# Local attention: the scores of two heads issued in turns on the two row halves of TensorE, heads taken in pairs, one operand copy per pair

## The chip, the cores and the metric

One core of one Trainium2 chip runs the whole program. The metric is the device time of one execution, in microseconds (us). TensorE is called PE here, its loading of the stationary operand PEld, VectorE DVE, ScalarE ACT, GpSimd POOL, and SyncE, which issues the DMAs, SP.

## The reference

Eight sequences of 256 tokens with 128 features go through a chain of layers (linear attention, mixtures of experts, latent attention, two layers of local attention with their feed-forward parts, second-order attention, a ternary feed-forward part and others). The change touches the local attention (two layers, 8 heads of 64 features, a window of 64). Cut to what matters:

```python
q = l2norm(q) * qs
k = l2norm(k) * ksc
q, k = rotary_xpos(q, k)
...
sim = jnp.einsum('bhwid,bhwjd->bhwij', bq, bk)      # scores, over the 64 features of a head
mask = (i < j) | (i > j + WINDOW) | (j == -1)
sim = jnp.where(mask, -jnp.finfo(sim.dtype).max, sim)
attn = jax.nn.softmax(sim, axis=-1)
out = jnp.einsum('bhwij,bhwjd->bhwid', attn, bv)
```

In the kernel a sequence of 256 tokens is two blocks of 128 queries: the first attends to 128 keys, the second to 256, and the band is put in by the mask. So one head of one sequence has 384 columns of scores, 128 of block 0 and 256 of block 1.

## The kernel before

**Streams, turns, stages.** The eight sequences are taken two at a time, as two streams, in four turns. Each engine has one program for each stage, written as a generator that yields due times. The function `weave` builds an engine's queue from it: it always takes the stream whose next step is due first, stream 0 at a tie, and the two streams have the same due times (LAG is 0). So an engine's queue is fixed at build time, and each engine works through its own strictly in order; between engines there are semaphores only. A step is everything between two yields, and its instructions stand together in the queue. `l3a` is the attention of a local-attention layer; it runs twice a turn, so there are eight stretches in which both streams go through it.

**Tiles.** Each stream has four banks `P[s][0..3]` of 512 float32 columns, which PE writes. Scores of an even head go to bank 0, of an odd one to bank 1; the turned exponentials go back to the same bank; the values are summed in bank 2 (heads 0 to 3) and bank 3 (heads 4 to 7); the transposed operands of a pair of heads are made in bank 3. `l3_sm`, `l3_pT` (in `scr`) have two slots each, for even and odd heads.

**A head, engine by engine.** One pair of heads has its 128 features of q and of k side by side. `l3_pair` (PE, L743) makes four transposes, 2 of q and 2 of k, into bank 3. `l3_keep_pair` (ACT, L1261 to L1263) copies them with three instructions: the even head's q into the upper 64 rows of one part of `qTm`, the odd head's q into the lower 64 rows of another part, and k whole into `l3_kT`. The other rows of `qTm` are zero; DVE clears it once at the start of the program (L1499). `l3_scores` (PE, called L523 in the profile, the line of the helper `mm`) multiplies over all 128 rows, of which 64 are zero: one product of 128 columns and one of 256, each of which the profile shows as two records. `l3_mask` (DVE, L1749) adds the band and finds the bound for the exponent, in two instructions; `l3_exp` (ACT, L1271) takes the two exponentials with their sums; `l3_turn` (PE, L761) transposes the three 128-column blocks; `l3_keep_pT` (DVE, L1755) copies them out; `l3_values` (PE, L523, 64 columns) multiplies with v, in three products of two records. After heads 3 and 7 `l3_divide` (DVE, L1762, L1765) divides by the sums, `l3_o_turn` (PE, L782) turns the result, and ACT copies it for the output product.

**Waits.** Scores of head h wait for the pair's copy (`l3_te`) and, from head 2 on, for the copy of the turned block of head h-2 (`l3_pte`), since they go to the same bank. The pair transposes wait for the copy of the pair before (`l3_te`). ACT's pair copy waits for the transposes (`l3_tp`), and for pairs 2 and 3 for the last scores that read the same slot (`l3_s`).

**Order.** In PE's queue, step h of a stream is: scores of h, turn of h-1, values of h-2, and in steps 1, 2 and 4 the transposes of pairs 1, 2 and 3. In ACT's queue, step h is exp of h and after h = 1, 2, 4 the copy of a pair. In DVE's, step h is mask of h, copy of the turned block of h-1, and at h = 6 the first division. Each step of stream 0 is followed by the same step of stream 1.

```python
for h in range(LH + 2):
    yield L3_HEADS + 3 * h
    if h < LH:
        l3_scores(s, L, h)
    if 0 < h <= LH:
        l3_turn(s, L, h - 1)
    if h > 1:
        l3_values(s, L, h - 2)
    if h in L3_PAIR:
        l3_pair(s, L, L3_PAIR[h])
```

Of the kernel before, what the change touches and what calls it, by code (L numbers as in the profile page):

```python
# [27 lines left out]
SEQ = 256  # L28
# [9 lines left out]

LH, LD, HID, WIN = 8, 64, 341, 64
FT = [128, 128, 85]  # L40
L3_PAIR = {1: 1, 2: 2, 4: 3}

H2, DH2 = 8, 16

H3, DH3 = 16, 64
# [207 lines left out]
def build(nc, x_in, small_in, l1_in, l3_in, l5_in, l7_in, const_in, constr_in, out):  # L253
    with ExitStack() as ctx:
        def sb(name, shape, dt=F32):
            return ctx.enter_context(nc.sbuf_tensor(name, shape, dt))
# [39 lines left out]
        res = [sb(f"res{s}", [128, 2, D]) for s in S2]  # L296
        xT = [sb(f"xT{s}", [128, SEQ]) for s in S2]
        shT = [sb(f"shT{s}", [128, SEQ]) for s in S2]
        qTm = [sb(f"qTm{s}", [128, 2, 2, SEQ]) for s in S2]
        stats = [sb(f"stats{s}", [128, 2, 6]) for s in S2]  # L300
        mv = [sb(f"mv{s}", [128, 2, 2]) for s in S2]
        ve = [sb(f"ve{s}", [128, 2]) for s in S2]
# [7 lines left out]
        def view(s, at, *dims):  # L310
            n = int(np.prod(dims))
            ap = scr[s][:, at:at + n]
            if len(dims) == 2:
                return ap.rearrange("p (a b) -> p a b", a=dims[0])
            if len(dims) == 3:
                return ap.rearrange("p (a b c) -> p a b c", a=dims[0], b=dims[1])
            return ap
# [39 lines left out]

        l3_a = [[view(s, a, 512) for a in (5120, 3072)] for s in S2]
        l3_b, l3_bq = [view(s, 5632, 512) for s in S2], [view(s, 3584, 512) for s in S2]
        l3_kT = [view(s, 3072, 2, 256) for s in S2]  # L360
        l3_sm, l3_pT = [view(s, 3584, 2, 384) for s in S2], [view(s, 4352, 2, 384) for s in S2]
        l3_o_tok, l3_oT = [view(s, 0, 2, 512) for s in S2], [view(s, 1024, 4, 256) for s in S2]
        l3_hn, l3_hnT = [view(s, 3072, 2, 128) for s in S2], [view(s, 3328, 256) for s in S2]
# [46 lines left out]
            (("l3_qkv", 6), ("l3_sqd", 2), ("l3_ss", 2), ("l3_rn", 3), ("l3_qnd", 2), ("l3_ad", 1), ("l3_rot", 3),  # L410
             ("l3_qin", 2), ("l3_len", 3), ("l3_qsq", 2), ("l3_rotq", 1)))
        l3_vin, l3_tp, l3_te = signal("l3_vin", 4), signal("l3_tp", 8), signal("l3_te", 8)
        l3_s, l3_smd, l3_e, l3_pt, l3_pte = (signal(n, 16) for n in
            ("l3_s", "l3_smd", "l3_e", "l3_pt", "l3_pte"))
        l3_o, l3_on, l3_otp, l3_ot = (signal(n, 4) for n in ("l3_o", "l3_on", "l3_otp", "l3_ot"))
        l3_y, l3_hs, l3_hnd, l3_hnp, l3_hnTd, l3_y2, l3_xbd = (signal(n, 2) for n in
            ("l3_y", "l3_hs", "l3_hnd", "l3_hnp", "l3_hnTd", "l3_y2", "l3_xbd"))
# [97 lines left out]
        def _(pe):  # L515
# [6 lines left out]
            def mm(out_, lhsT, rhs, start=True, stop=True):  # L522
                return pe.matmul(out_, lhsT, rhs, start=start, stop=stop)  # L523
# [220 lines left out]
                                           l3_tok[s][:, k, t, 128 * p:128 * p + 128], ident)  # L744
                ins.then_inc(l3_tp[s], 1)

            def l3_scores(s, L, h):
                pe.wait_ge(l3_te[s], l3_te.at(turn[s], 4 * L + h // 2))
                if h == 0:
                    pe.wait_ge(l3_vin[s], l3_vin.at(turn[s], 2 * L + 1))  # L750
                if h > 1:
                    pe.wait_ge(l3_pte[s], l3_pte.at(turn[s], 8 * L + h - 2))
                q, k, o = qTm[s][:, h // 2 % 2, h % 2, :], l3_kT[s][:, h // 2 % 2, :], P[s][h % 2]
                mm(o[:, 0:128], q[:, 0:128], k[:, 0:128])
                mm(o[:, 128:384], q[:, 128:256], k).then_inc(l3_s[s], 1)

            def l3_turn(s, L, h):

# [281 lines left out]
            def pe_l3a(s, L):  # L1040
                yield 0
                transpose_x(s, 3 + 2 * L)
                yield 1
                transposed(s, 3 + 2 * L)
                for n in range(4):
                    l3_project(s, L, n)
                yield 8
                l3_project_v(s, L)
                yield L3_HEADS - 1
                l3_pair(s, L, 0)  # L1050
                for h in range(LH + 2):
                    yield L3_HEADS + 3 * h
                    if h < LH:
                        l3_scores(s, L, h)
                    if 0 < h <= LH:
                        l3_turn(s, L, h - 1)
                    if h > 1:
                        l3_values(s, L, h - 2)
                    if h in L3_PAIR:
                        l3_pair(s, L, L3_PAIR[h])  # L1060
                    if h == 7:
                        l3_o_turn(s, L, 0)
                yield L3_HEADS + 3 * LH + 5
                l3_o_turn(s, L, 1)
                yield L3_HEADS + 3 * LH + 6
                l3_out(s, L)
# [90 lines left out]
        def _(act):  # L1157
# [99 lines left out]
            def l3_keep_pair(s, L, p):  # L1257
                act.wait_ge(l3_tp[s], l3_tp.at(turn[s], 4 * L + p))
                if p > 1:
                    act.wait_ge(l3_s[s], l3_s.at(turn[s], 8 * L + 2 * p - 3))  # L1260
                nc.scalar.copy(qTm[s][0:64, p % 2, 0, :], P[s][3][0:64, 0:256])  # L1261
                nc.scalar.copy(qTm[s][64:128, p % 2, 1, :], P[s][3][64:128, 0:256])
                nc.scalar.copy(l3_kT[s][:, p % 2, :], P[s][3][:, 256:512]).then_inc(l3_te[s], 1)  # L1263

            def l3_exp(s, L, h):

# [138 lines left out]
            def act_l3a(s, L):  # L1405
                yield 0
                keep_shifted(s, 3 + 2 * L)
                yield 2
                l3_square(s, L, 0)
                l3_keep_q(s, L, 0)  # L1410
                yield 3
                l3_square(s, L, 1)
                l3_square_q(s, L, 0)
                yield 9
                l3_keep_q(s, L, 1)
                yield 10
                l3_square_q(s, L, 1)
                yield 10.5
                l3_keep_v(s, L)
                yield L3_HEADS - 1  # L1420
                l3_keep_pair(s, L, 0)
                for h in range(LH):
                    yield L3_HEADS + 3 * h
                    l3_exp(s, L, h)
                    if h in L3_PAIR:
                        l3_keep_pair(s, L, L3_PAIR[h])
                for g in range(2):
                    yield L3_HEADS + 3 * LH + 5 * g
                    l3_keep_oT(s, L, g)
# [64 lines left out]
        def _(dve):  # L1494
# [1 line left out]
            dve.wait_ge(s_const, 16)  # L1496
            dve.wait_ge(s_first, 16)
            for s in S2:
                v.memset(qTm[s][:, :, :, :], 0.0)  # L1499
                ins = v.memset(shT[s][64:128, 0:1], 0.0)  # L1500
            ins.then_inc(s_zd, 1)

# [237 lines left out]

            def l3_mask(s, L, h):

                dve.wait_ge(l3_s[s], l3_s.at(turn[s], 8 * L + h))
                if h == 0:
                    dve.wait_ge(l3_rn[s], l3_rn.at(turn[s], 3 * L + 2))
                a = 96 + 2 * (h % 2)
                settle(dve)
                for t, (lo, hi) in enumerate(((0, 128), (128, 384))):
                    ins = v.tensor_tensor_reduce(l3_sm[s][:, h % 2, lo:hi], P[s][h % 2][:, lo:hi], C("band", lo, hi),  # L1749
                                                 inverses(s, t, 0)[:, h:h + 1], 3.0e38, ALU.add, ALU.min, tiny[s][:, a + t:a + t + 1])  # L1750
                ins.then_inc(l3_smd[s], 1)
# [257 lines left out]
            def dve_l3a(s, L):  # L2009
# [17 lines left out]
                l3_cosines(s, L, 1)  # L2027
                yield 13
                l3_rotated(s, L, 3)
                for h in range(LH + 1):  # L2030
                    yield L3_HEADS + 3 * h
                    if h < LH:
                        l3_mask(s, L, h)
                    if h:
                        l3_keep_pT(s, L, h - 1)
                    if h == 6:
                        l3_divide(s, L, 0)
                yield L3_HEADS + 3 * LH + 4
                l3_divide(s, L, 1)
                yield L3_HEADS + 3 * LH + 8  # L2040
# [303 lines left out]
```

## Time and profile before

| | |
|---|---|
| median of 3 runs | 2146.6 us (2145.1 to 2147.09) |
| the profiled execution | 2146.59 us, span 2144.8 us |
| PE busy | 1739.7 us, 81% |
| PEld busy | 1437.3 us, 67% |
| DVE busy | 1121.4 us, 52% |
| ACT busy | 934.8 us, 44% |
| POOL busy | 302.0 us, 14% |
| mean granted clock of PE | 0.876 |

The span runs from the first to the last instruction. Busy is the time in which at least one instruction of the engine is recorded. Matmuls are pipelined, so a record of PE lasts longer than the distance to the next one; what a group costs PE is the distance between starts, which the chain shows. PEclk is the granted share of TensorE's full 2.4 GHz.

### The profile page before, as it was taken

The numbers are of one execution on the slowest core, as the hardware profiler recorded it, in microseconds if no ns is written. First come the engines' busy times: TensorE is split into PE (matmuls) and PEld (weight loads), VectorE is DVE, ScalarE is ACT, GpSimd is POOL, SyncE is SP. The second block draws the span as 40 slices with busy tenths as digits, with TensorE's granted clock in tenths as the row PEclk, the third lists the DMA queues.
The fourth block names the chain that finished last, engine by engine and source line by source line (L and its number), as shares of the span: only waits on it lengthen the run. The fifth ranks groups of instructions, "written<-read, shape, count | busy, mean of one in ns | idle before, by whom it ended". The sixth has DMA issues, their size and how long they took to land.

```text
span 2144.8 us, 31155 instructions
## 1 busy us (share of the span) xinstructions
PE 1739.7 (81%) x11536; PEld 1437.3 (67%) x11536; DVE 1121.4 (52%) x3260; ACT 934.8 (44%) x2592; POOL 302.0 (14%) x295
## 2 busy tenths in 40 slices
PE   5986977989798697797978968778897896877888
PEld 5864756768686475575867746657686774665768
DVE  4466573155446657325545565732554557663255
ACT  1263564353216456435322545642532255564353
POOL 0004041000000413100000041310000004221000
PEclk9997988989798898798979889879897988987989
DMA  6100001010110000101011000010101100001000
GB/s 252 52 4 1 1 1 67 1 79 1 70 55 1 1 1 1 67 1 79 1 70 55 1 1 1 1 67 1 79 1 70 55 1 1 1 1 67 1 1 6
DMA packets 7382, 65.15 MB, mean 30 GB/s; under 512 B 576, under 2 KB 4672, under 8 KB 4800
## 3 DMA queue, kind: packets, MB, share of 16 engines
q1 hardware_dynamic: 7232, 63.17, 7.5%
q8 instruction: 92, 1.51, 0.3%
q14 instruction: 58, 0.48, 0.1%
HBM read 62.12 MB, written 1.05 MB: 29 GB/s over the span
## 4 chain that ended last, share of the span: by engine, by line
PE 67%; DVE 21%; ACT 6%; issue 3%; POOL 1%; DMA 1%; DVEq 0%; SPq 0%; POOLq 0%; ACTq 0%
PE P L523 62%; DVE scr L453 3%; DVE tiny L1667 2%; PE P L761 2%; ACT scr L1309 1%; DVE stats L1520 1%; DVE x L1532 1%; DVE scr L1732 1%; POOL rstd L2125 1%; PE P L743 1%; PE P L535 1%; ACT opr L1208 1%; DVE scr L1739 1%; DVE scr L1717 1%; DVE tiny L1698 1%
## 5 line engine op out<-in xcount | busy, mean ns | idle before, releaser
L2125 POOL TENSOR_TENSOR rstd<-ve,const 128x2 f32<-128x2 f32 x80 | 56.8, 709 | 1427.5 <-DVE ve L1526 1417.9
L523 PE MATMUL P<-scr 128*32 128x256 f32 (+4 forms) x2112 | 217.8, 347 | 16.6 <-ACT scr L1309 8.2
L523 PE MATMUL P<-opr 128*128 128x256 f32 (+1 forms) x896 | 188.8, 327 | 42.6 <-ACT opr L1215 29.7
L523 PEld LDWEIGHTS P<-opr 128*128 128x128 f32 x896 | 154.1, 222 | 70.0 <-issue 56.7
L523 PEld LDWEIGHTS P<-scr 128*128 128x128 f32 (+2 forms) x2112 | 162.2, 156 | 55.0 <-issue 13.1
L523 PE MATMUL P<-xT,region_a 128*128 128x256 f32 x640 | 162.7, 405 | 0.0
L535 PE MATMUL P<-const,x 128*128 128x128 f32 x160 | 41.1, 348 | 126.9 <-DVE x L1532 79.8
L1749 DVE CUSTOM_DVE_ANT_0 scr<-P,const,tiny 128x128 f32<-128x128 f32 (+1 forms) x256 | 96.4, 415 | 85.4 <-PE P L523 84.7
L523 PEld LDWEIGHTS P<-region_a,scr 128*128 128x128 f32 x1152 | 138.7, 192 | 3.3
L523 PE MATMUL P<-xT,region_b 128*128 128x256 f32 x576 | 140.6, 400 | 0.0
L523 PE MATMUL P<-region_a,scr 128*128 128x128 f32 x1152 | 139.6, 275 | 0.0
L523 PEld LDWEIGHTS P<-xT,region_a 128*128 128x128 f32 x640 | 126.0, 205 | 16.8
L1271 ACT ACTIVATE scr<-scr,tiny 128x128 f32<-128x128 f32 (+1 forms) x256 | 114.3, 448 | 52.4 <-DVE tiny L1749 50.5
L523 PE MATMUL P<-region_b,shT 128*128 128x512 f32 x192 | 104.5, 689 | 32.2 <-DVE scr L1717 23.1
L523 PE MATMUL P<-opr,constr 128*128 128x256 f32 x512 | 108.4, 305 | 21.3 <-DVE scr L1658 20.7
L523 PE MATMUL P<-scr,qTm 128*128 128x128 f32 (+1 forms) x512 | 117.8, 364 | 8.4 <-ACT scr L1263 8.4
L523 PEld LDWEIGHTS P<-region_b,scr 128*128 128x128 f32 (+1 forms) x1024 | 121.8, 191 | 3.6 <-issue 0.9
L523 PE MATMUL P<-region_b,scr 128*128 128x128 f32 (+1 forms) x1024 | 123.9, 276 | 0.2
L523 PEld LDWEIGHTS P<-xT,region_b 128*128 128x128 f32 x576 | 113.3, 202 | 15.1
L2139 POOL TENSOR_TENSOR tiny<-tiny,const 128x8 f32<-128x8 f32 (+1 forms) x48 | 107.9, 2258 | 89.2 <-DVE tiny L1704 89.2
L1181 ACT ACTIVATE scr<-P,small 128x256 f32<-128x256 f32 x128 | 53.8, 471 | 149.1 <-PE P L523 148.5
L535 PEld LDWEIGHTS P<-const,x 128*128 128x128 f32 x160 | 19.2, 162 | 143.4 <-DVE x L1532 79.1
(196 smaller groups left out, 3370.7 us busy)
## 6 DMA issues: line engine op xcount, KB each, us to landing
region_a<-in_l SPq DMA_DIRECT2D x4, 4096.0 KB, 12.2
region_b<-in_l SPq DMA_DIRECT2D x4, 3456.0 KB, 11.0
region_b<-in_l SPq DMA_DIRECT2D x4, 3114.0 KB, 11.1
region_a<-in_l SPq DMA_DIRECT2D x4, 2816.0 KB, 9.8
small<-in_small SPq DMA_DIRECT2D x1, 2588.0 KB, 23.7
const<-in_const SPq DMA_DIRECT2D x1, 1304.5 KB, 6.6
region_b<-in_constr SPq DMA_DIRECT2D x1, 1280.0 KB, 9.3
x<-in_x SPq DMA_DIRECT2D x8, 128.0 KB, 2.2
```

Source lines behind the costliest of these rows:

```text
L453: ins = engine.tensor_tensor(b[:, :, k, :], q[:, :, 1 - k, :], sin, ALU.mult)
L523: return pe.matmul(out_, lhsT, rhs, start=start, stop=stop)
L535: ins = pe.transpose(P[s][0][:, 128 * t:128 * t + 128], src[s][:, t, :], ident)
L743: ins = pe.transpose(P[s][3][:, 256 * k + 128 * t:256 * k + 128 * t + 128], l3_tok[s][:, k, t, 128 * p:128 * p + 128], ident)
L761: ins = pe.transpose(P[s][h % 2][:, 128 * b:128 * b + 128], l3_sm[s][:, h % 2, 128 * b:128 * b + 128], ident)
L1181: ins = nc.scalar.activation(ex_h[s][:, e % 2, f, :], P[s][2 * e % 3][:, 256 * f:256 * f + 256], ACT.Relu, bias=W("l1_b1", 4 * e + f, 4 * ...
L1208: nc.scalar.mul(qmask[s][i], f32(qst[s]), C(name, i, i + 1)).then_inc(done[s], 1)
L1271: ins = nc.scalar.activation(b, b, ACT.Exp, scale=-1.0, bias=tiny[s][:, a + t:a + t + 1], accum_out=tiny[s][:, 128 + 8 * t + h:129 + 8 * t ...
L1667: v.tensor_reduce(m_tok[s][:, :, j], P[s][0][:, :].rearrange("p (t k) -> p t k", t=2), X, ALU.max).then_inc(l2_su[s], 1)
L1749: ins = v.tensor_tensor_reduce(l3_sm[s][:, h % 2, lo:hi], P[s][h % 2][:, lo:hi], C("band", lo, hi), inverses(s, t, 0)[:, h:h + 1], 3.0e38, ...
L2125: g.tensor_tensor(rstd[s][:, :], ve[s][:, :], C("mhalf", 0, 2), ALU.pow).then_inc(rstd_ready[s], 1)
L2139: g.tensor_tensor(tiny[s][:, 32 + a:32 + b], tiny[s][:, a:b], C("mhalf", 0, b - a), ALU.pow).then_inc(l3_rn[s], 1)
```

## The change

q and k of a pair are kept together in one tile `qkT` (rows: the 128 features of the pair; then slot, q or k, token), with a single ACT copy of 128x512. A head's scores now multiply over its own 64 rows alone, upper half for the even head, lower half for the odd one. PE issues them for the pair together, in turns: 128 columns of the even head, 128 of the odd, 256 of the even, 256 of the odd, with one semaphore count for the pair. The clearing of `qTm` is gone. The order of the stage is written out anew on PE, ACT and DVE, by rounds of one pair. PE: pairs 0 and 1 transposed ahead; in round p scores of pair p, then the values of both heads of pair p-1, then the transposes of pair p+1 (p = 1, 2) or the output turn (p = 3), then the turns of both heads. Scores of pair p wait for both copies of the turned blocks of pair p-1. ACT: both first pairs copied ahead; then exp of each head, with the copy of the next pair after the exps of heads 2 and 4. DVE: both masks, the first division in round 3, then both copies.

```diff
-L3_PAIR = {1: 1, 2: 2, 4: 3}
-        qTm = [sb(f"qTm{s}", [128, 2, 2, SEQ]) for s in S2]
+        qkT = [sb(f"qkT{s}", [128, 2, 2, SEQ]) for s in S2]
-        l3_kT = [view(s, 3072, 2, 256) for s in S2]
...
+        l3_s = signal("l3_s", 8)
+        l3_smd, l3_e, l3_pt, l3_pte = (signal(n, 16) for n in ("l3_smd", "l3_e", "l3_pt", "l3_pte"))
...
-            def l3_scores(s, L, h):
-                pe.wait_ge(l3_te[s], l3_te.at(turn[s], 4 * L + h // 2))
-                if h == 0:
+            def l3_scores(s, L, p):
+
+                pe.wait_ge(l3_te[s], l3_te.at(turn[s], 4 * L + p))
+                if p == 0:
                     pe.wait_ge(l3_vin[s], l3_vin.at(turn[s], 2 * L + 1))
-                if h > 1:
-                    pe.wait_ge(l3_pte[s], l3_pte.at(turn[s], 8 * L + h - 2))
-                q, k, o = qTm[s][:, h // 2 % 2, h % 2, :], l3_kT[s][:, h // 2 % 2, :], P[s][h % 2]
-                mm(o[:, 0:128], q[:, 0:128], k[:, 0:128])
-                mm(o[:, 128:384], q[:, 128:256], k).then_inc(l3_s[s], 1)
+                else:
+                    pe.wait_ge(l3_pte[s], l3_pte.at(turn[s], 8 * L + 2 * p - 1))
+                for lo, hi, at, n in ((0, 128, 0, 128), (128, 256, 128, 256)):
+                    for k in range(2):
+                        qk = qkT[s][64 * k:64 * k + 64, p % 2, :, :]
+                        ins = mm(P[s][k][:, at:at + n], qk[:, 0, lo:hi], qk[:, 1, 0:n])
+                ins.then_inc(l3_s[s], 1)
...
                 l3_pair(s, L, 0)
-                for h in range(LH + 2):
-                    yield L3_HEADS + 3 * h
-                    if h < LH:
-                        l3_scores(s, L, h)
-                    if 0 < h <= LH:
-                        l3_turn(s, L, h - 1)
-                    if h > 1:
-                        l3_values(s, L, h - 2)
-                    if h in L3_PAIR:
-                        l3_pair(s, L, L3_PAIR[h])
-                    if h == 7:
-                        l3_o_turn(s, L, 0)
+                l3_pair(s, L, 1)
+                for p in range(LH // 2 + 1):
+                    yield L3_HEADS + 6 * p
+                    if p < LH // 2:
+                        l3_scores(s, L, p)
+                    if p:
+                        yield L3_HEADS + 6 * p + 0.5
+                        l3_values(s, L, 2 * p - 2)
+                        l3_values(s, L, 2 * p - 1)
+                    if p < LH // 2:
+                        yield L3_HEADS + 6 * p + 2
+                        if p in (1, 2):
+                            l3_pair(s, L, 1 + p)
+                        if p == 3:
+                            l3_o_turn(s, L, 0)
+                        yield L3_HEADS + 6 * p + 3
+                        l3_turn(s, L, 2 * p)
+                        yield L3_HEADS + 6 * p + 4
+                        l3_turn(s, L, 2 * p + 1)
...
                 if p > 1:
-                    act.wait_ge(l3_s[s], l3_s.at(turn[s], 8 * L + 2 * p - 3))
-                nc.scalar.copy(qTm[s][0:64, p % 2, 0, :], P[s][3][0:64, 0:256])
-                nc.scalar.copy(qTm[s][64:128, p % 2, 1, :], P[s][3][64:128, 0:256])
-                nc.scalar.copy(l3_kT[s][:, p % 2, :], P[s][3][:, 256:512]).then_inc(l3_te[s], 1)
+                    act.wait_ge(l3_s[s], l3_s.at(turn[s], 4 * L + p - 2))
+                nc.scalar.copy(qkT[s][:, p % 2, :, :], P[s][3][:, :].rearrange("p (w n) -> p w n", w=2)).then_inc(l3_te[s], 1)
...
                 l3_keep_pair(s, L, 0)
+                l3_keep_pair(s, L, 1)
                 for h in range(LH):
-                    yield L3_HEADS + 3 * h
+                    yield L3_HEADS + 6 * (h // 2) + 1.5 + h % 2
                     l3_exp(s, L, h)
-                    if h in L3_PAIR:
-                        l3_keep_pair(s, L, L3_PAIR[h])
+                    if h in (2, 4):
+                        l3_keep_pair(s, L, 1 + h // 2)
...
             for s in S2:
-                v.memset(qTm[s][:, :, :, :], 0.0)
                 ins = v.memset(shT[s][64:128, 0:1], 0.0)
...
-                dve.wait_ge(l3_s[s], l3_s.at(turn[s], 8 * L + h))
+                dve.wait_ge(l3_s[s], l3_s.at(turn[s], 4 * L + h // 2))
...
-                for h in range(LH + 1):
-                    yield L3_HEADS + 3 * h
-                    if h < LH:
-                        l3_mask(s, L, h)
-                    if h:
-                        l3_keep_pT(s, L, h - 1)
-                    if h == 6:
+                for p in range(LH // 2):
+                    yield L3_HEADS + 6 * p + 1
+                    l3_mask(s, L, 2 * p)
+                    yield L3_HEADS + 6 * p + 1.5
+                    l3_mask(s, L, 2 * p + 1)
+                    if p == 3:
                         l3_divide(s, L, 0)
+                    yield L3_HEADS + 6 * p + 3.5
+                    l3_keep_pT(s, L, 2 * p)
+                    yield L3_HEADS + 6 * p + 4.5
+                    l3_keep_pT(s, L, 2 * p + 1)
```

## Rows read from the trace of the kernel before

**Rows 1.** The page's chain that ended last, shares by engine.
```profile
PE 67%; DVE 21%; ACT 6%; issue 3%; POOL 1%; DMA 1%; DVEq 0%; SPq 0%; POOLq 0%; ACTq 0%
```
**Rows 2.** Table of the eight stretches, first transpose to last value; first, and sum.
```profile
core 0: us, PE busy (x) PEld busy (x) DVE busy (x) ACT busy (x) POOL busy (x), PEclk, DMA share, GB/s
208.00:242.50 34.50, 33.06 (x248) 30.38 (x248) 22.59 (x90) 24.52 (x90) 2.05 (x1) 0.94 0.01 1
...
sum 279.50, PE 268.82 PEld 246.95 DVE 181.91 ACT 202.15 POOL 16.42; mean PE 33.60 PEld 30.87 DVE 22.74 ACT 25.27 POOL 2.05
```
**Rows 3.** The chain from 218 to 228, in order of time: start, us, what.
```profile
218.09 0.62 PE P L523 x6
218.70 0.44 PE P L743 x4
219.15 0.66 PE P L523 x4
219.80 0.33 PE P L761 x3
```
**Rows 4.** Timeline from 208 to 214.7: start, us, engine, line, what (idle before, releaser).
```profile
208.01 1.97 PE L743 MATMUL P<-const,scr 128*128 128x128 f32 x8 [10.29 <-DVE scr L1739]
209.17 0.37 ACT L1261 COPY qTm<-P 64x256 f32<-64x256 f32 x1 [8.36 <-PE P L743]
...
209.92 0.37 ACT L1263 COPY scr<-P 128x256 f32<-128x256 f32 x1
...
210.35 3.02 PE L523 MATMUL P<-scr,qTm 128*128 128x128 f32 x12 [0.36 <-ACT scr L1263]
...
212.23 0.35 DVE L1749 CUSTOM_DVE_ANT_0 scr<-P,const,tiny 128x128 f32<-128x128 f32 x1 [3.67 <-PE P L523]
...
213.03 0.40 ACT L1271 ACTIVATE scr<-scr,tiny 128x128 f32<-128x128 f32 x1 [1.71 <-DVE tiny L1749]
...
213.92 0.39 ACT L1271 ACTIVATE scr<-scr,tiny 128x128 f32<-128x128 f32 x1
...
214.06 0.55 PE L761 MATMUL P<-const,scr 128*128 128x128 f32 x3 [0.69 <-ACT scr L1271]
...
214.65 0.56 DVE L1755 COPY scr<-P 128x384 f32<-128x384 f32 x1 [0.28 <-PE P L761]
```
**Rows 5.** Timeline of PE and PEld in another stage, 469 to 472: column halves, then 128 columns.
```profile
470.19 1.52 PE L523 MATMUL P<-scr 128*64 128x256 f32 x16
471.64 1.08 PE L523 MATMUL P<-opr 128*128 128x256 f32 x7
...
471.64 0.99 PEld L523 LDWEIGHTS P<-opr 128*128 128x128 f32 x8 [0.17 <-issue]
```
**Rows 6.** Groups by line and shape: a 128x512 copy of ACT, the division of DVE.
```profile
L1250 ACT COPY scr<-P 128x512 f32<-128x512 f32 x32 | 18.8, 586 | 34.2 <-DVE scr L1739 29.9 <-PE P L523 4.3
L1765 DVE TENSOR_TENSOR scr<-P,tiny 128x256 f32<-128x256 f32 x64 | 24.2, 420 | 6.4 <-PE P L523 5.6
```
**Rows 7.** Timeline at 226 to 228: a head's scores and the mask behind them.
```profile
226.38 0.82 PE L523 MATMUL P<-scr,qTm 128*128 128x128 f32 x4
...
227.39 0.35 DVE L1749 CUSTOM_DVE_ANT_0 scr<-P,const,tiny 128x128 f32<-128x128 f32 x1 [0.81 <-PE P L523]
```
**Rows 8.** Table of three short stretches, columns as in rows 2.
```profile
188.10:191.50 3.40, 1.13 (x2) 0.30 (x2) 3.33 (x6) 2.42 (x20) 3.40 (x4) 1.00 0.00 0
191.50:194.90 3.40, 2.67 (x3) 1.18 (x4) 3.33 (x8) 0.59 (x1) 3.40 (x2) 0.50 0.00 0
...
210.30:214.00 3.70, 3.02 (x12) 2.38 (x12) 1.77 (x11) 1.97 (x8) 0.00 (x0) 0.77 0.02 4
```
**Rows 9.** Timeline of the program's start, 8 to 15.
```profile
8.01 0.91 DVE L1499 MEMSET qTm<- 128x1024 f32 x1 [8.01 <-DMA const<-in_const]
...
10.32 3.83 DVE L1507 TENSOR_TENSOR xpos<-const,small 128x128 f32<-128x128 f32 x8
...
14.35 1.09 PE L535 MATMUL P<-const,x 128*128 128x128 f32 x4 [14.35 <-DVEq L1513]
```

More of the change, by code:

```diff
@@ L412, in build @@
         l3_vin, l3_tp, l3_te = signal("l3_vin", 4), signal("l3_tp", 8), signal("l3_te", 8)
-        l3_s, l3_smd, l3_e, l3_pt, l3_pte = (signal(n, 16) for n in
-            ("l3_s", "l3_smd", "l3_e", "l3_pt", "l3_pte"))
+        l3_s = signal("l3_s", 8)
+        l3_smd, l3_e, l3_pt, l3_pte = (signal(n, 16) for n in ("l3_smd", "l3_e", "l3_pt", "l3_pte"))
         l3_o, l3_on, l3_otp, l3_ot = (signal(n, 4) for n in ("l3_o", "l3_on", "l3_otp", "l3_ot"))
```

## The prediction

> **What bounds the kernel now.** I read the chain that ended last first: TensorE (PE) carries 67% of it [rows 1]. The change touches one stage, the heads part of local attention. It runs eight times (four turns, two layers), both streams together, and a table of its eight stretches gives 279.5 us, 13% of the span, with PE busy 268.8 us of it [rows 2]. Inside a stretch the chain is PE alone: values 0.62, a pair of transposed operands 0.44, scores 0.66, turning the exponentials 0.33, one group right after another [rows 3]. So a unit (one head of one stream) costs 1.65 us of PE, 0.44 more where it also makes a pair, and VectorE (DVE) and ScalarE (ACT) fit inside it. What is good about the old order is this: between a head's scores and its turn PE has the work of another head. Only the start is thin: eight transposes, then three ACT copies, then scores at a low clock [rows 4].
>
> **The change, step by step.** I lay the new order out by hand, because it moves who waits for whom. Units below are us after the first score record of a round (a round is one pair of heads of both streams, four rounds per stage).
>
> *Scores.* Before, a pair of heads cost 2 x 0.66 = 1.31 [rows 3]. Now its two heads lie in two row halves. No row of this kernel uses row halves. The nearest is the column-halved values of another stage: 16 records, 8 of 256 and 8 of 128 columns, fill 1.45 us [rows 5]. By the pitch of the scores (0.66 for two of each) they would take 8/2 x 0.66 = 2.62 one by one and 1.31 when two run together. So halves do run together there, and 0.14 is left for leaving the mode; 0.17 of idle weight loading stands at the other border [rows 5]. Bounds for a pair: 0.66 (full overlap) and 1.31 (none). I take 0.66, as the column row has it, plus 0.30 for each stretch in the mode, so 1.62 for both streams' pairs. Saved on PE: 2.62 - 1.62 = 1.0 per round, 32 us over 32 rounds.
> The Trainium skill says in TensorEngine Tiling (Array Packing), Key Properties, that changing the tiling mode drains TensorE. The column rows agree, with their 0.30; if a row-half switch drained nothing, the sum would be 32 x 0.30 = 10 us lower.
>
> *The pair copy.* Three ACT copies (about 0.37 each, 1.1) become one of 128x512, which takes 0.59 in the same program [rows 6]. ACT is not the bound before, so alone this is worth nothing.
>
> *The order of ACT.* This is the step that decides. In rounds 1 and 2 ACT's queue is: exp of head a stream 0, copy of the next pair stream 0, exp a stream 1, copy stream 1, exp b stream 0, exp b stream 1. PE's queue is: scores of both streams, values of four heads, pair transposes stream 0, stream 1, then four turns. So the copy stands ahead of three of the four exps and waits for transposes that PE issues after all values:
> - PE: scores 1.62, values 4 x 0.67 = 2.68 (0.62 and the 0.05 that goes to the neighbour), pair of stream 0 0.44: issued at 4.74, complete at about 4.9 [rows 3].
> - ACT: exp a of stream 0 could be done at 3.0 (scores end 1.0: 0.17 to enter the mode, 0.66, and a tail of 0.16, the record group's 0.82 against its 0.66; DVE starts 0.19 later [rows 7], exp 0.80 after that and PE 1.03 after the exp's start [rows 4]). Then ACT stands still until 4.95. Copy 0.59, exp 0.89, copy 0.59, exp 1.03 until PE can use it [rows 4, 6]: turn of b stream 0 starts at 8.05.
> - DVE takes the turned block 0.59 after that start and copies 0.56 [rows 4]; scores of the next round may write the bank at 9.25.
> Before, the same work (four units, two pairs) was 4 x 1.65 + 2 x 0.44 = 7.5. PE's own work is 1.62 + 2.68 + 0.88 + 1.32 = 6.5, so it idles 2.75 in each of these rounds, in pieces behind the exps.
>
> *Round 0* has no values to cover the exps. Scores, mask, then four exps at 0.89: last turn starts at 5.7, next scores at 6.05. *Round 3* has no copy in ACT, but the division of the first half now stands in DVE between the masks (about 0.9 per stream, two 0.42 and a reciprocal [rows 6]) and PE's output transposes ahead of all four turns wait for it: divide of stream 1 ends at 5.8, turns 6.3 to 7.6, the copies on DVE let the last values end at 10.6.
> *The start.* Both pairs are now made before the first scores, and both use the same bank, so the second waits for the copy of the first: 0.86 of transposes at the low clock, 0.3 to the copy, 0.59, twice nested over two streams; first scores at 5.4 after the first transpose instead of 2.34 [rows 4].
>
> Sum at full clock: 5.4 + 6.05 + 2 x 9.25 + 10.6 = 40.55 per stage. Before: 34.9, from the first transpose to the last value (279.5 / 8 [rows 2]). So +5.65 x 8 = +45.
>
> *The clock.* Its two levels are 1.00 (2.4 GHz) and 0.50 (1.2 GHz). PE was granted 1.00 over 188.1 to 191.5 with 1.13 busy of 3.40, and 0.50 just after; before the scores it was low after a sparse stretch too, and averages 0.77 over 210.3 to 214.0 although PE worked almost all of it [rows 8]: back at full about 1.7 after 210.3, 4.0 after the transposes began, so a return costs about 4.0 x 1/2 = 2.0. After the change the start has gaps and round 0 is sparse (1.3 of turns in 4.4), so I let round 0 run at 0.50 (+1.2: scores 0.85 later, turns 0.33) and round 1 pay the full return (+2.0). The ends of rounds 1 and 2 are as sparse (about 1.3 of 4.0), and may or may not lose the clock: half the price each, +1.0 and +1.0. Together +5.2 x 8 = +42, between 0 and 8 x 7.2 = +58.
>
> *The clearing of the old query tile.* Two memsets of 0.91 on DVE stand ahead of the scale tables, which end just before PE's first transpose at 14.35 [rows 9]. Off: -1.9, between -2.3 and 0. Nothing changes on SP, on POOL or in DMAs; the semaphore counts change without work. DVE does the same masks and copies.
>
> Sum: 45 + 42 - 2 = +85. The profiled execution took 2146.59 (span 2144.8), which is the median of the runs, 2146.6. Forecast **2232**. A measurement of this kernel tells about 0.2%, 4 us, from no change.
>
> **Rivals.**
> 1. *Order stalls, clock holds.* For: PE is still busy 70% of rounds 1 and 2. Against: [rows 8], and a return after a gap is what every stage start shows. 2146.6 + 45 - 2 = 2190. Chance 0.2.
> 2. *The row halves do not run together.* For: no row shows them; weight loads of 128 columns may queue. Then a pair costs 1.31: round 0 about +1.0 (second stream's exps start later), the others +1.2 to +1.3 each, 4.7 x 8 = +37: about 2269. Weight loads alone in turn (8 x 0.11 = 0.88 a pair) would give +13 (0.22 a pair). Chance of this case 0.13.
> 3. *Faster: PE stays the bound.* If ACT had its copy's input before it is done with exp a, at 3.0, nothing on ACT would block, PE would keep its queue full and only the saved scores count: 2146.6 - 32 - 2 = 2113. The place is ACT's wait for the pair transposes; it decides at 3.0 against my 4.95, and the values ahead of it (2.68) would have to be under 0.8. Both queues are written in this order, so chance 0.04. The same page of the Trainium skill (TensorEngine Tiling, Theoretical Speedup) promises up to 2x for a contract dimension of 64 or less, and taken alone it forecasts this side; the scores' share on the column rows bears the 2x out, the path does not.
> 4. *The two cancel* (stalls half as long as laid out, clock holds): within 4 us of before, 0.01.
>
> **How the numbers follow.** The forecast case has 0.62, and by itself spans 2205 to 2255 with the clock's bounds and the switch. The range reaches down to rival 1 with a stall somewhat shorter than laid out (2178), and up to rival 2 (2272). Faster: 0.04. Same: 0.01. Slower: 0.95.
>
> **What the changed profile would show.** Each stage's stretch 34.9 grows to about 45 (right if 42 to 48). ACT's pair copy waits some 2 us for the pair transposes in rounds 1 and 2 of each stage, 16 or so long waits; PE's turns wait for exps, and scores for DVE's copy of the turned block; PE idles 2.5 or more per round. Score records of the two halves start in near pairs, a pair's eight records in 0.7 to 0.9. First scores 5 us or more after the first transpose. Granted clock of a stretch under 0.85, where it was 0.91 to 0.94. PE's first transpose at about 12.4. The prediction is wrong if the pair copy does not wait, if the stages stay under 38, or if a pair's scores need 1.3.

## The result and the profile after

The changed kernel takes 2229.5 us (median of 4 runs, 2226.95 to 2232.26) against 2146.2; the ratio is 1.0389, 95% interval 1.0371 to 1.0407: slower by 83 us. The forecast was 2232.

The same table of the eight heads' stretches, first transpose to last value, now for the kernel after (first, longest and sum; columns as in [rows 2]):

```profile
core 0: us, PE busy (x) PEld busy (x) DVE busy (x) ACT busy (x) POOL busy (x), PEclk, DMA share, GB/s
203.00:247.70 44.70, 36.66 (x251) 29.30 (x252) 23.29 (x92) 20.32 (x74) 2.11 (x1) 0.82 0.00 1
...
756.50:804.20 47.70, 40.78 (x251) 33.06 (x251) 23.26 (x91) 20.21 (x74) 2.08 (x1) 0.73 0.00 1
...
sum 366.70, PE 306.29 PEld 244.54 DVE 186.48 ACT 167.44 POOL 16.62; mean PE 38.29 PEld 30.57 DVE 23.31 ACT 20.93 POOL 2.08
```

366.7 against 279.5 [rows 2]: +87.2, where the span grew by 2226.6 - 2144.8 = 81.8. The start of the program gives 3.0 back, and 2.4 is spread over the other stages. ACT has 35 us less to do in these stages and they take longer: what grew is waiting, at a lower clock (0.73 to 0.84 per stretch, 0.91 to 0.94 before).

The rounds of the first stage, same view of the kernel after: start, round 0, 1, 2, and 3 with the last values.

```profile
203.00:208.50 5.50, 4.07 (x16) 3.00 (x16) 0.62 (x2) 1.76 (x3) 2.11 (x1) 0.50 0.00 0
208.50:216.00 7.50, 5.33 (x29) 3.44 (x28) 4.37 (x19) 4.31 (x17) 0.00 (x0) 0.73 0.01 2
216.00:226.50 10.50, 8.57 (x61) 6.83 (x60) 5.11 (x20) 4.68 (x18) 0.00 (x0) 0.87 0.00 0
226.50:235.80 9.30, 7.37 (x63) 5.88 (x62) 5.10 (x20) 4.68 (x18) 0.00 (x0) 1.00 0.01 2
235.80:247.70 11.90, 11.32 (x88) 10.15 (x88) 8.09 (x31) 4.88 (x18) 0.00 (x0) 0.86 0.00 1
```

Round 2 of this stage ran wholly at the full clock, so it can be laid beside the hand-made schedule (9.25). Its timeline, kernel after (lines between left out):

```profile
226.52 1.74 PE L520 MATMUL P<-qkT 64*128 64x128 f32 x16
...
228.19 2.89 PE L520 MATMUL P<-scr 128*128 128x64 f32 x24
228.45 0.40 ACT L1276 ACTIVATE scr<-scr,tiny 128x128 f32<-128x128 f32 x1 [2.45 <-DVE tiny L1754]
...
230.92 1.04 PE L740 MATMUL P<-const,scr 128*128 128x128 f32 x8
231.56 0.59 ACT L1268 COPY qkT<-P 128x512 f32<-128x512 f32 x1 [2.13 <-PE P L740]
...
232.93 0.57 ACT L1268 COPY qkT<-P 128x512 f32<-128x512 f32 x1
233.08 0.55 PE L761 MATMUL P<-const,scr 128*128 128x128 f32 x3 [0.79 <-ACT scr L1276]
...
234.44 0.55 PE L761 MATMUL P<-const,scr 128*128 128x128 f32 x3 [0.81 <-ACT scr L1276]
...
235.32 0.55 PE L761 MATMUL P<-const,scr 128*128 128x128 f32 x3 [0.33 <-ACT scr L1276]
...
235.79 2.88 PE L520 MATMUL P<-qkT 64*128 64x128 f32 x16
```

What to see: both streams' scores of a pair, 16 records, take 1.67 from 226.52 to 228.19 (forecast 1.62), where four single heads took 2.6. ACT's exp of head a starts at 228.45; then ACT has nothing it may do until the pair transposes are out, and the copy starts at 231.56, 5.04 into the round, after a wait of 2.13. The third exp's turn follows at 234.44, the next scores at 235.79: a round of 9.27. The chain of waits over the same window says it in shares, kernel after:

```profile
by line: PE P L520 49.3%; ACT scr L1276 28.5%; PE P L761 10.9%; issue 5.6%; ACT qkT L1268 5.0%; PE P L740 4.6%
```

Before, such a stretch was PE alone [rows 3]; now a third of it is ACT.

### The profile page after: what moved, and what is told of

The parts are those of the page before. It is cut to its first block, busy times and chain, and to the rows that moved or that the text cites. A ratio compares the mean times of both kernels' runs of the same rounds, so it can differ in the third digit from the quotient of the medians.

```text
span 2226.6 us, 30977 instructions
## 1 busy us (share of the span) xinstructions
PE 1774.0 (80%) x11536; PEld 1430.6 (64%) x11536; DVE 1119.0 (50%) x3258; ACT 899.0 (40%) x2464; POOL 301.5 (14%) x295
## 4 chain that ended last, share of the span: by engine, by line
PE 65%; DVE 21%; ACT 8%; issue 4%; POOL 1%; DMA 1%; DVEq 0%; SPq 0%; POOLq 0%; ACTq 0%
PE P L520 59%; DVE scr L450 3%; ACT scr L1276 3%; DVE tiny L1672 2%; PE P L740 2%; PE P L761 2%; ACT scr L1314 1%; DVE stats L1525 1%; DVE x L1537 1%; DVE scr L1737 1%; POOL rstd L2133 1%; PE P L532 1%; ACT opr L1215 1%; DVE scr L1744 1%; DVE scr L1722 1%
## 5 line engine op out<-in xcount | busy, mean ns | idle before, releaser
L740 PE MATMUL P<-const,scr 128*128 128x128 f32 x256 | 51.2, 357 | 97.8 <-DVE scr L1744 87.0
L520 PE MATMUL P<-scr,region_a 128*128 128x256 f32 x512 | 111.6, 380 | 0.9 <-DVE scr L1864 0.9
```

Of the source, the lines that this page charges most:

```text
L740: ins = pe.transpose(P[s][3][:, 256 * k + 128 * t:256 * k + 128 * t + 128], l3_tok[s][:, k, t, 128 * p:128 * p + 128], ident)
```

## The experiments

All ratios are to the kernel before, with 95% intervals.

**The two halves of the change, one at a time.** First the row halves and the single copy in the old order:

```diff
-                q, k, o = qTm[s][:, h // 2 % 2, h % 2, :], l3_kT[s][:, h // 2 % 2, :], P[s][h % 2]
+                r = 64 * (h % 2)
+                q, k, o = qkT[s][r:r + 64, h // 2 % 2, 0, :], qkT[s][r:r + 64, h // 2 % 2, 1, :], P[s][h % 2]
```

> The kernel before with its own order, but the scores of each head on its own 64 rows and one copy per pair; no two heads are issued together, so nothing overlaps. Theory (the new order costs, the row halves do not): scores keep 0.66 a head, 16 stretches per stage enter and leave the mode at 0.30 each, 4.8 x 8 = +38, the shorter copies at the start and the missing memsets -6: about 2178. Rival, the mode is free: 2140. Rival, the row halves themselves make the new kernel slow: 2220 or more.

Measured: 2374.2, ratio 1.1053 (1.1032 to 1.1074). The theory missed by 196 us. The bound of the last rival (2220 or more) is met, but not as it had it, since the new kernel runs the same products without this loss. The first stage, the time from its last row-half product on, and the third stage up to where its clock rises:

```profile
202.90:267.90 65.00, 64.33 (x250) 51.60 (x251) 23.39 (x91) 21.18 (x74) 2.08 (x1) 0.50 0.00 1
258.80:273.20 14.40, 14.33 (x69) 13.93 (x69) 4.08 (x13) 3.21 (x8) 0.00 (x0) 0.50 0.00 1
...
797.60:856.90 59.30, 58.67 (x223) 45.95 (x223) 21.12 (x85) 21.13 (x74) 2.06 (x1) 0.50 0.00 1
```

PE is busy 64.3 of 65.0 us and its clock is 0.50 throughout; the eight stages last 62.3 to 64.9. In three of them the clock rises 59 us in, 3.5 to 4.0 after the last row-half product. In the other five it is still 0.50 at the end, and stays there through 11.3 to 14.6 us of dense full-height work behind the last row-half product (second line). Taken at that clock the mode costs what was expected (scores of a head 1.58 from start to the next group, 217.94 to 219.52, against 2 x 0.66 and the border). What was not foreseen is that dense work did not bring the clock back. More on that below.

Then the new order with the old operands:

```diff
-                        qk = qkT[s][64 * k:64 * k + 64, p % 2, :, :]
-                        ins = mm(P[s][k][:, at:at + n], qk[:, 0, lo:hi], qk[:, 1, 0:n])
+                        ins = mm(P[s][k][:, at:at + n], qTm[s][:, p % 2, k, lo:hi], l3_kT[s][:, p % 2, 0:n])
```

> The new order with the old operands: zero-padded queries over 128 rows, three copies per pair, the memsets. Theory (the order is what costs): slower than the new kernel, because both of its savings are gone: scores of both streams +1.0 in rounds 1 to 3 and +0.7 in round 0, ACT's pair copies +0.5 twice at the start and twice in each of rounds 1 and 2, so +6.7 x 8 = +54, about 2283 (2260 to 2300). Rival, the row halves or the mode are what costs: at or below the kernel before, 2146, or at least well below 2229.

Measured: 2284.9, ratio 1.0646 (1.0628 to 1.0664), as the theory has it. The new order is what costs, with the old operands 139 us over the kernel before; the row halves, the single copy and the missing memsets give 55 of them back. So the operands are a gain in this order and a large loss in the old one: the two parts of the change don't add.

**The wait.** The copies of pairs 2 and 3 behind the exps of heads 3 and 5:

```diff
-                    if h in (2, 4):
+                    if h in (3, 5):
                         l3_keep_pair(s, L, 1 + h // 2)
```

> The new kernel with ACT's copies of pairs 2 and 3 behind the exps of heads 3 and 5 instead of 2 and 4; nothing else. Theory (the copy blocks three exps): rounds 1 and 2 shrink from 9.3 to 7.5 at full clock, limited then by DVE's copies of the turned blocks; 2 x 1.75 x 8 = -28, and a part of the clock's loss in these rounds comes back (0 to -16): 2185 to 2202. Rival, the thin rounds come from the exps' own length and not from the wait: within 5 of 2229.

Measured: 2177.7, ratio 1.0137 (1.0117 to 1.0156), 52 us less than the new kernel, for one line. Round 2 takes 7.28 in all eight stages (distance between the first score records of two rounds), where the expectation had 7.5; it was 9.3 to 10.9. Round 1 is 8.1 to 12.6, as it starts at the low clock. So the copy's place in ACT's queue is what stretched the rounds; the time is also 7 us better than the expected range. The 52 are stall and clock together: round 3, whose order is the same, got shorter too, from 11.5 in the mean of the stages to 10.55.

**Is it the issuing in turns that overlaps the halves?** The same products, head by head:

```diff
-                for lo, hi, at, n in ((0, 128, 0, 128), (128, 256, 128, 256)):
-                    for k in range(2):
+                for k in range(2):
+                    for lo, hi, at, n in ((0, 128, 0, 128), (128, 256, 128, 256)):
```

> The new kernel with the four score products of a pair in another order: both of the even head, then both of the odd one. If issuing in turns is what makes the row halves overlap, a pair takes 1.1 to 1.3 instead of 0.66 at full clock (only the records at the border of the heads meet): +0.5 to +0.65 a pair, 4 to 5 per stage with the slow rounds at more, +32 to +45: 2260 to 2275. Rival, TensorE overlaps the halves in whatever order they stand: within 5 of 2229.

Measured: 2229.3, ratio 1.0385 (1.0367 to 1.0402), the same as in turns. The rival holds. In round 2 of the first stage the records of the scores last 1.75, and the values start 1.67 after them, where the kernel after has 1.74 and 1.67:

```profile
228.00 1.75 PE L520 MATMUL P<-qkT 64*128 64x128 f32 x16
229.67 1.55 PE L520 MATMUL P<-scr 128*128 128x64 f32 x12
```

In the trace the first records of the two heads start 13 ns apart although both products of the even head stand ahead of the odd head's in the program (7 ns apart when issued in turns): TensorE takes the other half's work forward by itself. The Trainium skill says in TensorE: Matmul & The Clock Gate, Part 3, that weight loads are pulled ahead and matmuls stay strictly in their order. By start times this trace does not agree for products on different row halves, and the measurement decides.

**The clock.** Idle products in PE's gaps, written to a spare part of a bank (the cut line of waiting, in round 2, is for the copy that frees it):

```diff
+                        fill = ((2, 2, 1, 1), (0, 3, 3, 1), (0, 3, 3, 1), (0, 0, 0, 0))[p]
...
+                        for _ in range(fill[s]):
+                            mm(spare, ident, ident)
                         l3_turn(s, L, 2 * p)
...
+                        for _ in range(fill[2 + s]):
+                            mm(spare, ident, ident)
                         l3_turn(s, L, 2 * p + 1)
```

> The new kernel with idle products added (128 columns each, results never read) in PE's gaps between the turns of rounds 0 to 2: 6 in round 0, 7 each in rounds 1 and 2, per stage. They do no needed work. Theory (thin ends of the rounds lower the clock, which costs about 5 us a stage): part of it comes back, 2229 goes down by 10 to 35, to 2195 to 2219. Rival (the clock has no part in it, the rounds are the stalls alone): they only delay PE, 2229 to 2245.

Measured: 2199.9, ratio 1.0252 (1.0235 to 1.0269): more work and 30 us less. The first stage of it, by rounds 0 to 3:

```profile
208.00:215.20 7.20, 6.55 (x41) 4.84 (x40) 4.38 (x19) 4.32 (x17) 0.00 (x0) 0.80 0.01 2
215.20:224.50 9.30, 8.93 (x76) 7.57 (x74) 5.11 (x20) 4.69 (x18) 0.00 (x0) 1.00 0.00 0
224.50:233.80 9.30, 9.05 (x75) 7.60 (x74) 5.11 (x20) 4.69 (x18) 0.00 (x0) 1.00 0.01 2
233.80:244.50 10.70, 9.80 (x87) 8.85 (x87) 8.11 (x31) 4.78 (x18) 0.00 (x0) 1.00 0.01 2
```

The clock stays at 1.00 from round 1 on, and in all eight stages the rounds are 7.23, 9.27, 9.27 and 10.69, within a hundredth, which are the full-clock rounds of the prediction (9.25, 9.25, 10.6). What they took beyond this in the kernel after was the clock. The Trainium skill, TensorE: Matmul & The Clock Gate, What's actually happening, says that throttled is the default state and activity releases it; these rows agree, the first experiment and the ones below show that not all activity does.

**The start, and a better order.** Pair 1 in round 0:

```diff
-                l3_pair(s, L, 1)
...
-                        if p in (1, 2):
+                        if p < 3:
                             l3_pair(s, L, 1 + p)
...
-                l3_keep_pair(s, L, 1)
...
+                    if h in (1, 3, 5):
                         l3_keep_pair(s, L, 1 + h // 2)
```

> The kernel with the copies behind the exps, and pair 1 transposed in round 0 instead of ahead of it, its copy behind the exp of head 1. Theory: the first scores come 3.1 us earlier, round 0 takes 0.6 longer because its copies stand in ACT's queue: -2.5 x 8 = -20, from 2178 to about 2158 (2148 to 2165). Rival (the second pair ahead fills time that is lost anyway): 2178 within 5.

Measured: 2143.6, ratio 0.9988 (0.9978 to 0.9997), 34 less than the kernel with the copies moved, more than expected. The first scores come at 1.90 after the first transpose instead of 5.48, round 0 takes 7.5 to 7.7, and round 1, which started at the low clock in the kernel it is made from, takes 7.44 in every stage. The start gives 3.6 x 8 = 29 and round 0 takes 1 of it; what was not expected is that round 1, now at the full clock in all eight stages (1.00), gives 2.2 x 8 = 18 more. The two profiled executions differ by 39 in span, so some 7 of the 46 are lost again in other stages.

Then everything that stood ahead of the turns without need was moved behind them (the diff is against the kernel just above; its moves were not tried one by one):

```diff
-                        if p < 3:
-                            l3_pair(s, L, 1 + p)
-                        if p == 3:
-                            l3_o_turn(s, L, 0)
+                        if p == 0:
+                            l3_pair(s, L, 1)
...
                         l3_turn(s, L, 2 * p + 1)
+                        if p in (1, 2):
+                            l3_pair(s, L, 1 + p)
+                        if p == 3:
+                            l3_o_turn(s, L, 0)
...
                     if h in (1, 3, 5):
+                        yield L3_HEADS + 6 * (h // 2) + 4.5
                         l3_keep_pair(s, L, 1 + h // 2)
...
-                    if p == 3:
+                    if p == 2:
+                        yield L3_HEADS + 6 * p + 2.5
                         l3_divide(s, L, 0)
```

> The kernel with pair 1 in round 0, reordered further: in rounds 1 and 2 each stream's pair transposes stand behind its last turn, and all pair copies behind both exps of both streams; the first division stands in round 2 behind the masks, the first output transposes in round 3 behind each stream's last turn. Theory (a round is as long as the chain scores, masks, exps, turns, copies, once PE has nothing ahead of the turns that could stand behind): round 0 -0.4, rounds 1 and 2 -0.7 each (to 6.7), round 3 -1.3 (to 9.2), 3.1 x 8 = -25: 2144 becomes about 2119 (2112 to 2130), clear below the kernel before. Rival (DVE's and ACT's own work bounds these rounds): 2144 within 5.

Measured: 2116.4, ratio 0.9865 (0.9848 to 0.9881): the best kernel of this study, 29 us under the kernel before and 113 under the changed one, with the same instructions. Rounds 1 to 3 take 6.68 (expected 6.7), 7.33 (6.7) and 9.22 (9.2). Its eight stretches (first and sum), and the queue of PE over round 2:

```profile
204.70:236.80 32.10, 30.25 (x250) 26.41 (x251) 22.57 (x91) 20.21 (x74) 2.08 (x1) 0.93 0.01 1
...
sum 258.90, PE 243.82 PEld 212.81 DVE 180.80 ACT 166.81 POOL 16.84; mean PE 30.48 PEld 26.60 DVE 22.60 ACT 20.85 POOL 2.10
```

```profile
220.28 1.67 PE L520 MATMUL P<-qkT 64*128 64x128 f32 x16
221.89 2.89 PE L520 MATMUL P<-scr 128*128 128x64 f32 x24
224.61 1.15 PE L761 MATMUL P<-const,scr 128*128 128x128 f32 x9
225.60 0.60 PE L740 MATMUL P<-const,scr 128*128 128x128 f32 x4
...
227.61 1.58 PE L520 MATMUL P<-qkT 64*128 64x128 f32 x16 [0.64 <-DVE scr L1761]
```

The turns of this round no longer wait, the clock of a stretch is back at 0.91 to 0.93, and the one gap left in round 2 is DVE's, whose division now stands there; round 1, without it, is 0.65 shorter.

With the old operands in this order:

> The reordered kernel with the old operands: zero-padded queries over 128 rows, three copies per pair, the memsets. What are the row halves worth in this order? Theory: scores of both streams take 2.62 instead of 1.62 in a round and PE's own work (7.5 with a pair) becomes the bound of rounds 1 and 2, +3.3 a stage, the start +0.5, the memsets +2: 2116 + 32 = 2148 (2138 to 2160), so the reordered rounds alone win nothing over the kernel before. Rival (the order alone wins and the halves nothing): within 5 of 2118.

Measured: 2181.5, ratio 1.0161 (1.0147 to 1.0175). So the row halves with their single copy are worth 65 us here, twice the expected 32, and the order alone loses against the old one. Its stretches sum to 313.7 against 258.9. Round 3 is +1.1 as expected, round 2 +1.2 against +0.8; rounds 0 and 1 grew by 1.5 to 3.1 each. Two things that the estimate had left out are in the trace: part of them runs at the low clock (second line, round 1 of the first stage), and the scores of the next round wait for the last of three copies of ACT, which stand behind the exps (first line).

```profile
225.84 2.89 PE L521 MATMUL P<-scr,qTm 128*128 128x128 f32 x16 [0.45 <-ACT scr L1271]
...
217.00:227.00 10.00, 9.55 (x64) 8.79 (x64) 4.86 (x20) 5.83 (x22) 0.00 (x0) 0.87 0.00 0
```

In five stages round 1 is wholly at the full clock and 1.5 longer; in the other three part of it is at the low clock and it is 3.1 longer.

**What keeps the clock low in the row-half mode?** Three kernels beside the first. The scores of two streams together, stream 1 on the other half:

```diff
+                for lo, hi, at, w in ((0, 128, 0, 128), (128, 256, 128, 256)):
+                    for s in S2:
+                        h = n ^ s
+                        r = 64 * (h % 2)
+                        qk = qkT[s][r:r + 64, n // 2 % 2, :, :]
+                        ins = mm(P[s][h % 2][:, at:at + w], qk[:, 0, lo:hi], qk[:, 1, 0:w])
```

> The old order by single heads with row halves, but the two heads that are issued together belong to the two streams: stream 1 takes the heads of a pair in the other order, so its head always lies in the other row half; DVE copies stream 1's turned block before its next mask. One stretch in the mode per step (8 per stage), no stall of ACT's copy behind anything, and no wait for both heads of a pair. Theory A (the border of the mode costs 0.30, the clock suffers from PE's idle gaps): a step of both streams takes 3.2 instead of 3.31, 3.8 instead of 4.15 with a pair, clock full as before: about 2127 (2115 to 2140). Theory B (what held the clock at 0.50 through the whole stage of the old order with row halves is the leaving and entering of the mode between dense work): the clock stays low here too, and the stage takes near twice its time: 2300 or more.

Measured: 2181.6, ratio 1.0166 (1.0149 to 1.0183): neither. At the full clock the steps are as laid out (3.10 from 221.74 to 224.84, 3.78 with a pair), but the first 12 us are not:

```profile
221.70:232.00 10.30, 10.05 (x92) 8.63 (x92) 7.46 (x31) 7.32 (x27) 0.00 (x0) 1.00 0.01 2
204.20:216.00 11.80, 8.15 (x38) 6.54 (x38) 4.54 (x20) 5.95 (x20) 2.11 (x1) 0.50 0.01 1
```

The scores of step 2 wait 2.16 for ACT's copy of pair 1 of the second stream (a wait that I overlooked, the same kind as the one this study is about), and with this gap the clock stays low to 220.0.

The kernel before with a tiny product on 64 rows ahead of each head's scores:

```diff
+                mm(o[:, 384:392], ident[0:64, :], ident[0:64, 0:8])
                 mm(o[:, 0:128], q[:, 0:128], k[:, 0:128])
```

> The kernel before, scores over 128 rows as ever, with one extra product of 8 columns on 64 rows ahead of each head's scores (results never read): PE enters and leaves the row-half mode 16 times a stage with almost no work in it. Theory B (borders of the mode keep the clock at 0.50): the heads' stages nearly double, 2350 or more. Theory C (it is the columns that run on 64 rows alone that keep it low): the clock stays as before, the cost is 128 x (0.30 + 0.11) = +52: about 2198.

Measured: 2215.5, ratio 1.0324 (1.0306 to 1.0341), nearer theory C but above it. Its first stage:

```profile
205.40:217.00 11.60, 11.21 (x38) 8.79 (x39) 3.33 (x14) 5.94 (x21) 2.05 (x1) 0.50 0.01 1
217.00:240.00 23.00, 23.00 (x166) 20.48 (x165) 12.81 (x53) 14.83 (x56) 0.00 (x0) 1.00 0.00 1
```

PE is busy 11.2 of 11.6 us and the clock is low; then it rises and stays. It does so 9.8 to 11.8 us into each of the eight stages, where the kernel before needs 4.0 to 6.1. So the borders with next to no work delay the rise and do not prevent it.

The two-stream kernel with both heads in the same half (`h = n` for `h = n ^ s`):

> The two-stream kernel with both streams' heads of a step in the same row half, so nothing overlaps, with the same 8 stretches in the mode per stage. Theory C (columns that run on one row half alone keep the clock from rising, whatever the borders): the heads' stages stay at 0.50 as in the first experiment, 2350 or more. Theory B (it is the number of borders): the clock comes back as in the two-stream kernel, and only the overlap is lost: 2182 + 8 x 8 x 0.66 = +42, about 2224.

Measured: 2247.6 (2234 to 2259), ratio 1.0453 (1.0413 to 1.0494), between the two. The first two stages of eight:

```profile
203.10:247.30 44.20, 39.78 (x248) 34.52 (x248) 23.12 (x90) 20.84 (x74) 2.07 (x1) 0.78 0.00 1
297.60:356.90 59.30, 55.65 (x248) 47.96 (x248) 23.27 (x90) 22.11 (x75) 2.04 (x1) 0.57 0.00 1
```

Five stages take about 44, one 51 and two 59.

The moment from which the clock stays at 1.00, counted from the first transpose of a stage, in all eight stages of each kernel:

- The kernel before: 4.0 to 6.1 us.
- Four stretches with both halves at work: 4.2 to 6.3 with pair 1 in round 0, 4.1 to 5.6 in the reordered kernel. (In the changed kernel the clock falls again in the thin rounds.)
- Sixteen short stretches with next to no work: 9.8 to 11.8.
- Eight with both halves at work: 15.7 to 21.6.
- Eight on one half alone: 18.4 to 20.0 in five stages, then 34.9, and 54.3 in two.
- Sixteen on one half alone: 59 in three stages, not within the stage in five.

The two kernels with eight stretches also idle 2.2 us early in the stage, which the kernel before does not, so their low start isn't the stretches' alone. Work on a single half and the number of borders both go with a late rise; how they share the effect with such a gap, and why the clock of the first experiment stays low behind the last stretch, these runs don't settle.

## Why the prediction was right, and where not

- *The order of ACT*: shown. The copy waits 2.13 and starts 5.04 into the round (forecast 4.95), the round at full clock is 9.27 (9.25), and moving the copy alone took 52 us away. All sixteen pair copies of rounds 1 and 2 wait, 2.05 to 5.5 each. The saving PE was given (1.0 per round) is there, 1.67 for both streams' pairs, and lies inside the wait. The terms given for 9.25 add up to 9.20 (8.05, 0.59 and 0.56). One sign did not show as written: busy time leaves PE idle 1.93 in such a round (9.30 less 7.37), not 2.5 or more, as records of PE last longer than the distance to the next; against 6.5 of own work by distances it is 2.8.
- *The start*: first scores at 5.48 in every stage (5.4).
- *Rounds 0 and 3*: round 0 was 7.25 to 7.59 (7.25 with its clock); round 3 10.69 at the full clock (10.6).
- *The clock*: forecast +5.2 a stage, +42. Measured: 366.7 / 8 = 45.8 a stage against 40.55 laid out for the full clock, so 5.3; the filled kernel gave 30 of the 42 back, rounds 1 to 3. That the loss is the clock's is shown; against the filled kernel, rounds 1, 2 and 3 lost 1.8, 0.9 and 0.8 in the mean of the stages (forecast 2.0, 1.0 and 1.0). But the size was an estimate by halves, and that it came out close is luck as much as rows: single rounds 1 vary from 9.9 to 13.7.
- *The row halves*: the overlap was taken from column rows and holds. What it hangs on the prediction did not ask: the halves overlap whether or not they are issued in turns, which is what the change was named for. It changed no number.
- *The clearing of the old tile*: mis-sized, -1.9 forecast with -2.3 as the bound, about -3.0 measured. Two rows of the kernel before, then the kernel after (the lines with three durations give the shortest, the median and the longest of the eight table products in ns):

```profile
10.96 2.42 POOL L2118 CAST constr<-region_b 128x2560 fp32r<-128x2560 f32 x1 [2.62 <-DMA region_b<-in_constr]
L1507 DVE TENSOR_TENSOR xpos<-const,small x8: 278/284/2403, 10.3 to 13.9; 128x128 f32<-128x128 f32 x8
...
7.62 1.70 DVE L1512 TENSOR_TENSOR xpos<-const,small 128x128 f32<-128x128 f32 x8
10.68 2.32 POOL L2126 CAST constr<-region_b 128x2560 fp32r<-128x2560 f32 x1 [2.60 <-DMA region_b<-in_constr]
...
11.32 1.09 PE L532 MATMUL P<-const,x 128*128 128x128 f32 x4 [11.32 <-DMA x<-in_x]
L1512 DVE TENSOR_TENSOR xpos<-const,small x8: 281/283/292, 7.6 to 9.0; 128x128 f32<-128x128 f32 x8
```

The eight table products take 1.70 where they took 3.83 [rows 9]. One of them is the whole difference: it started at 11.13, just behind POOL's long cast, and took 2403 ns, to 0.15 after the cast's end, where the others took 278 to 293. Now all eight are done before the cast starts. The term left this out: it took the memsets' own time alone. PE begins at 11.32 instead of 14.35 (12.4 was forecast), and then waits for its input, not for DVE. The Trainium skill, GPSIMD Engine Reference, 1. Specifications, names DVE instructions with two SBUF inputs among those that contend with GpSimd; this agrees, by the one product of 2403 ns. The two other kernels of this study with the memsets in them have such a product too, 2403 and 2405 ns. The cast was not moved by itself.
- The rivals: the unshown overlap (2) and the steady clock (1) are refuted. That the change would win with PE as the bound (3) was right about the place: with the copy and the other work out of the way, it does win.

## What to carry to other kernels

When work is regrouped into larger units, write out each engine's queue and ask of every instruction that feeds a later unit whether it stands ahead of one that the present unit needs: here one copy in front of three exponentials cost more than the overlap gave, and its place, one line, 52 us. A unit twice as large also doubles what must be in flight to cover its chain; if nothing more is in flight, the rest of the queue must be put behind the chain, not ahead of it. And a thin stretch on TensorE is paid twice, as idle time and as half speed for the dense work after it.

## What the runs showed of the hardware

- Products on different row halves overlap nearly in full (two pairs of heads in 1.67 instead of 2.62 at the full clock, entering and leaving the mode included), and do so in either order of issue; their first records start 7 or 13 ns apart.
- Work on one row half at a time between full-height work kept TensorE at 0.50 for 65.0 us at a stretch while it was busy 64.3 of them, and in five of eight stages it stayed there through 11.3 to 14.6 us of full-height work behind the last row-half product. The two orders with row halves whose clock rose about as early as before have both halves at work and only four stretches in the mode a stage; with 16 stretches and next to no work in them the clock rose only 9.8 to 11.8 us into the stage. The cause is open.
- A DVE product of two SBUF tiles that started just behind a GpSimd cast of 2.42 us took 2403 ns instead of 284.
- Harmless extra products in TensorE's gaps made the kernel 30 us faster.
